# A two-layer decoder on eight cores: attention in 64-row halves with values as weights, retention in four-head tiles, joined shared expert, roots on ScalarE

## The chip, the cores and the metric

One Trainium2 chip, eight of its cores. Every core runs the same program on its own sequence of 128 rows; nothing is exchanged between cores. The metric is the device time of the slowest core in microseconds (us). The engines are TensorE (PE; PEld is its weight load), VectorE (DVE), ScalarE (ACT), GpSimd (POOL) and SyncE (SP, which here only issues transfers).

## The reference

For each sequence x (128 rows of 128) with a context of 120 rows, two decoder layers:

```python
x = x + linear_attention(layernorm(x))                       # 16 heads of 8, elu+1 features, biases
x = x + layernorm_o(cross_attention(ctx, layernorm(x), mask))  # 16 heads of 64, keys: 120 context + 128 own rows
x = x + experts(layernorm(x))       # 32 experts of 64, the best 8 by sigmoid, and a shared expert
x = x + groupnorm(retention(layernorm(x)))  # 8 heads of 128, rope on 64, silu, decay mask, sum over heads
x = x + cross_attention(ctx, layernorm(x))  # 8 heads of 64, rope on the context's keys
x = x + ternary_down(gelu(ternary_up(x)))   # weights become -1, 0, 1 against a mean; both inputs divided by their root mean square
```

In a cross-attention head, with queries q and keys k of 64 numbers and values v: `sim = q @ k.T / 8` over 248 keys, `out = softmax(sim) @ v`, then all heads are joined and projected. All of it is in float32.

## The kernel before, in words

One program per core, written by hand for each engine. Every engine has a block of code that is its order of work; engines wait on semaphores (`wait_ge`) that others raise (`then_inc`). No scheduler changes this order. Where PE has nothing due, its code holds filler matmuls (`keep_warm`, bfloat16, results unused). PSUM has eight banks of 128 x 512 floats, named by number (`bank(b)`).

The weights come in packed tensors (`lin`, `xat0`, `moe`, `down`, `ret`, `xat1`, `ffn`), cut into pieces and issued by SP in the order of need at the start; only the constants `con` go through ACT's queue.

*First stage.* A norm, then linear attention: k and q go through exp, `kv_b` is the sum over rows, `den` its denominators, inverted by DVE. The output projection is added to x and a bias (`resb`, made by POOL) in bank 0.

*A norm* (`statistics`, `moments`, `centre`, `turn`, L800 to L826): DVE takes row statistics (`bn_stats`, `bn_aggr`), adds the epsilon (L809), POOL raises to the power -0.5 (L1325), DVE centres the rows and multiplies the identity by the inverse deviation (`turner`, L826), and one float32 matmul (`turn_h`) scales and transposes. DVE copies the result to `hT`, the input of the stage.

*Cross-attention 0* handles four units of four heads. The products of query and key weights are folded first (`folds`, 16 matmuls into `fold`), so a unit's 512 columns `t` are one set of products with `hT` (`transformed`). The scores are three products of high and low parts in a rounded float32 form (L496); `guard` (L468, L480) is a single rounded product from which DVE takes each row's maximum (L919), multiplies it into a diagonal (L796), and `take_off` (L527, L530 in layer 1) subtracts it in PSUM. ACT takes exponentials (`p_c` for the context's keys, `p_l` for the own rows). `weigh` (L549, L551) has the probabilities as weights and streams 65 columns, 64 of values and one of ones, whose result is the sum. DVE takes the reciprocal and multiplies (`o_n`), PE transposes (`turn`, L562), ACT copies (`o_t`, L1250), PE projects (`project`, L570). The unit's code on PE:

```python
for u in range(units):
    (scores_0, scores_1)[a](u)
    take_off(u)
    if u:
        weigh(u - 1)
```

*Cross-attention 1* has two units and forms queries and keys by projection. Two heads stand in one 128-row tile, and its scores are float32 products of 64-row halves (L511, L514), the two halves of a pair issued one behind the other.

*Experts.* Router logits, a sigmoid on ACT, the best 8 by DVE; four quads of experts in halves of 512 columns (gate and up), weighted by matmuls that spread the router's weights (L669), and the down products (L690 to L696) added in bank 7. The shared expert has two 64-column products of its own and a down product of its own.

*Retention.* For q and k three groups of four projections: `swap` (pairs exchanged), `rot`, `kept`; DVE multiplies by sine and cosine and adds, ACT takes silu, PE forms two heads' scores a bank and, behind DVE's decay, the products with values (L734).

*Ternary weights.* ACT takes absolute values, PE sums them, POOL makes the ternary weights in ten operations of 128 x 512 behind the rest of its work.

*Feed-forward.* The root mean squares are POOL's powers of 0.5 (L141 in the chain is its queue), the gelus ACT's. The last product is scaled by 1/rms and added to the residual in `y`.

## Time and profile before

| | us |
|---|---|
| runs | 115.25, 115.71, 124.9 |
| median | 115.71 |
| profiled execution | its own time is not given |
| its span, slowest core (core 3) | 116.5 |
| spans of cores 0 to 7 | 113.6, 112.2, 116.4, 116.5, 110.1, 113.2, 113.2, 110.4 |
| mean granted clocks of cores 0 to 7 | 0.955, 0.983, 0.915, 0.883, 0.997, 0.980, 0.998, 0.992 |

A span runs from a core's first to its last instruction. A granted clock of 1 is the higher of TensorE's two levels (2.4 GHz). Cores 2 and 3 show the lower clock in the second half of the execution; core 6 has the full clock to the end, and the rows further down are of core 6 where nothing else is said.

### The profile page before, as it was taken

The page shows a single profiled execution, that of the slowest core. Times are in us where ns is not written, and L with a number is a line of the kernel's source. Part 1 is how long each engine was busy: PE and PEld are TensorE (multiplying, and loading weights), DVE is VectorE, ACT ScalarE, POOL GpSimd, SP SyncE. Part 2 cuts the span into 40 slices and gives each one's busy share as a digit, 9 for nine tenths or more (in the row PEclk, how much of TensorE's full clock was granted, in tenths as well). Part 3 has the DMA queues.
Part 4 walks back from the last instruction along what each step waited for, and adds up shares of the span by engine and source line. Part 5 has one row for each costly group of instructions (what it writes and reads, how often), then busy time and mean ns, then how long its engine had stood idle before and what let it go on. Part 6 is the DMA issues. An engine that isn't in the chain of part 4 may idle for free.

```text
span 116.5 us, 2186 instructions; the slowest of 8 cores (110.1 to 116.5 us)
## 1 busy us (share of the span) xinstructions
PE 106.2 (91%) x686; PEld 82.2 (71%) x686; DVE 57.1 (49%) x179; ACT 47.5 (41%) x101; POOL 29.7 (26%) x36
## 2 busy tenths in 40 slices
PE   4863999899999999998999979999999997989980
PEld 1453765887797899958999829949545877974670
DVE  3543174286665413446987254845552683234232
ACT  2205163645465743286772000889111424630110
POOL 0221081200000000159984069923011000002010
PEclk9995558999999999999999999988888888888885
DMA  2899699999999400000000000000000000000000
GB/s 59 113 268 194 186 358 350 323 311 321 365 332 349 194 6 0 0 0 6 0 3 0 0 0 8 0 0 0 0 0 0 6 0 3 0 0 0 6 0 23
DMA packets 2875, 11.01 MB, mean 95 GB/s; under 512 B 440, under 2 KB 1456, under 8 KB 2224
## 3 DMA queue, kind: packets, MB, share of 16 engines
q1 hardware_dynamic: 2720, 10.79, 30.4%
q8 instruction: 6, 0.10, 0.4%
q10 hardware_dynamic: 144, 0.09, 0.3%
q14 instruction: 5, 0.04, 0.1%
HBM read 10.81 MB, written 0.07 MB: 93 GB/s over the span
## 4 chain that ended last, share of the span: by engine, by line
PE 80%; DMA 6%; DVE 4%; issue 3%; SPq 2%; POOLq 1%; POOL 0%; DVEq 0%; ACT 0%; ACTq 0%
PE psum L325 44%; DMA xat_sb<-xat 6%; PE psum L551 5%; PE psum L496 5%; PE psum L549 5%; PE psum L480 3%; PE psum L669 3%; PE psum L570 2%; PE psum L345 2%; PE psum L734 2%; PE psum L527 2%; PE psum L339 1%; PE psum L562 1%; SPq L294 1%; PE psum L468 1%
## 5 line engine op out<-in xcount | busy, mean ns | idle before, releaser
L325 PE MATMUL psum<-warm_b 128*128 128x512 bf16 (+1 forms) x69 | 20.2, 437 | 1.9 <-DVE warm_b L830 1.5
L325 PEld LDWEIGHTS psum<-warm_b 128*128 128x128 bf16 x69 | 7.4, 110 | 9.8 <-issue 8.6
L1325 POOL TENSOR_TENSOR rstd<-ag,half_n 128x1 f32<-128x1 f32 x6 | 3.3, 555 | 42.4 <-DVE ag L809 42.4
L551 PE MATMUL psum<-v_l,p_l 128*128 128x65 f32 x48 | 9.7, 286 | 0.0
L549 PE MATMUL psum<-v_c,p_c 120*128 120x65 f32 x48 | 9.2, 276 | 0.0
L919 DVE TENSOR_REDUCE nmax<-psum 128x4 f32<-128x992 f32 x6 | 7.1, 1190 | 3.4 <-PE psum L480 3.3
L325 PE MATMUL psum<-hT,moe_sb 128*128 128x128 f32 (+1 forms) x68 | 8.3, 278 | 0.0
L549 PEld LDWEIGHTS psum<-v_c,p_c 120*128 120x128 f32 x48 | 8.0, 201 | 0.4
L325 PEld LDWEIGHTS psum<-hT,moe_sb 128*128 128x128 f32 (+1 forms) x68 | 7.8, 189 | 0.1
L551 PEld LDWEIGHTS psum<-v_l,p_l 128*128 128x128 f32 x48 | 7.7, 202 | 0.0
L1145 ACT ACT_TABLE_LOAD x5 | 6.4, 1283 | 2.3 <-DVE v L841 2.3
L796 DVE TENSOR_TENSOR arena<-psum,rows_sb 128x512 f32<-128x512 f32 (+1 forms) x8 | 4.5, 558 | 4.1 <-PE psum L325 3.8
L938 DVE RECIPROCAL rsum<-psum 128x4 f32<-128x4 f32 (+1 forms) x8 | 1.4, 176 | 10.2 <-PE psum L551 10.2
L325 PEld LDWEIGHTS psum<-hT,ret_sb 128*128 128x128 f32 x48 | 5.5, 193 | 0.6 <-issue 0.6
L1341 POOL TENSOR_TENSOR wv_lo<-xat_sb,wv_hi 128x512 fp32r<-128x512 f32 x3 | 3.8, 1267 | 8.0 <-ACT wv_hi L1175 8.0
L325 PE MATMUL psum<-hT,ret_sb 128*128 128x128 f32 x48 | 5.7, 278 | 0.1
L1298 ACT ACTIVATE arena<-psum 64x512 f32<-64x512 f32 x2 | 1.2, 592 | 11.1 <-PE psum L325 11.1
L325 PE MATMUL psum<-xat_sb 64*128 64x128 f32 x32 | 3.9, 377 | 1.8 <-DMA xat_sb<-xat 1.8
L325 PEld LDWEIGHTS psum<-xat_sb 64*128 64x128 f32 x32 | 2.9, 253 | 3.5 <-issue 3.4
L1227 ACT ACTIVATE p_c<-psum,mcol 120x512 f32<-120x512 f32 x4 | 2.8, 688 | 6.3 <-PE psum L527 6.3
L1277 ACT ACTIVATE arena<-psum,con_sb 128x128 f32<-128x128 f32 x16 | 4.5, 361 | 1.1 <-PE psum L325 1.1
L992 DVE SCALAR_TENSOR_TENSOR arena<-psum,con_sb,arena 128x128 f32<-128x128 f32 x16 | 4.7, 342 | 0.3 <-ACT arena L1277 0.3
(231 smaller groups left out, 229.6 us busy)
## 6 DMA issues: line engine op xcount, KB each, us to landing
xat_sb<-xat SPq DMA_DIRECT2D x4, 512.0 KB, 10.3
ret_sb<-ret SPq DMA_DIRECT2D x1, 2048.0 KB, 26.0
xat_sb<-xat SPq DMA_DIRECT2D x1, 1280.0 KB, 13.6
down_sb<-down SPq DMA_DIRECT2D x1, 1152.0 KB, 21.1
moe_sb<-moe SPq DMA_DIRECT2D x1, 1104.0 KB, 15.9
moe_sb<-moe SPq DMA_DIRECT2D x1, 1024.0 KB, 17.9
...
```

The source lines that it names most:

```text
L325: return mm(out, w, m, start=True, stop=True)
L480: last = mm(bank(h)[:, i * KEYS:(i + 1) * KEYS], q, k, start=(a == 1), stop=True, skip_group_check=True)
L496: mm(out, k[:, keys], q[:, u, :], start=(j == 0), stop=False, skip_group_check=True)
L549: mm(out, p_c[u % 2][:, at:at + S], v_c[a][:, 4 * u + j, :], start=(n == 0), stop=False, skip_group_check=True)
L551: last = mm(out, p_l[u % 2][:, at:at + S], v_l[a][:, 4 * u + j, :], start=False, stop=True, skip_group_check=True)
L669: mm(bank(7, D), hw[:, j, i * S:(i + 1) * S], part(down, DOWN, "wd", (4 * j + i) * D, D), start=False, stop=False, skip_group_check=True)
L796: return V.tensor_tensor(out, a, b, ALU.mult)
L919: V.tensor_reduce(split(out, 2), src.rearrange("p b (h k) -> p b h k", h=2), AX_X, ALU.max, negate=True).then_inc(s["at_max"], 1)
L992: V.scalar_tensor_tensor(out=out, in0=up, scalar=b, in1=g, op0=ALU.add, op1=ALU.mult)\
L1145: A(warm[:, at:at + 1], ones_f[0:1, 0:1], func)
L1277: A(si[:, j, i * S:(i + 1) * S], bank(1 + j % 2)[:, i * S:(i + 1) * S], ACT.Silu, bias=vec("bg", 4 * j + i)).then_inc(s["mo_silu"], 1)
L1341: P.tensor_tensor(wv_lo[:, at], part(tile, table, "v", i * BANK, BANK), wv_hi[:, at].bitcast(F32), ALU.subtract).then_inc(s["wv_lo"], 1)
```

## The change

All stages change at once.

- *First stage:* three loads move to ACT's queue; the biases become one row each, added by a matmul with a row of ones; the folded weights go; context keys are projected (`context_keys`) around the output projection; the denominators are inverted by ACT as the exponential of a negative logarithm; the mask's column is made by POOL and PE.
- *Norms:* the epsilon is put into the statistics as a further group, one DVE operation centres and scales, and the turn is a transpose of one pass. The root is ACT's Ln and Exp in four of the norms, Sqrt ahead of the feed-forward and at the end; two stay on POOL.
- *Attention:* both layers have queries and keys in 64-row halves and float32 scores. In `weigh` the values are the weights (64 columns) and the probabilities stream; the two heads of a pair go to the two column halves of one bank, where the result stands transposed already. `sums` forms the denominators with 64 columns of ones, from the added probabilities `p_s` (POOL; in the last unit of layer 0 DVE's `p_t`; in that of layer 1 from both parts). ACT inverts them, DVE multiplies straight into `o_t`. The transposes, their copies, and the column of ones go. In layer 1 the second group's keys are copied by ACT, and the second guard has banks of its own.
- *Experts:* the sigmoid becomes 1/(1 + exp(-x)) (an exponential on ACT, an addition and a reciprocal on DVE); the shared expert's gate and up are one product of 128 columns, and its down product and the biases are one (`tail`).
- *Retention:* the swapped projections go (16 instead of 24); DVE rotates even and odd halves; scores are the sum of 64-row halves (kept) and 32-row tiles, four at a time (rotated); decay takes three operations.
- *Ternary weights:* three DVE operations per matrix instead of ten on POOL together, two of the first in attention 0.
- ACT's table loads are eight instead of five.

```diff
...
-            piece(lin, lin_d, LIN, "wk", "wv", "lin_in")
-            piece(lin, lin_d, LIN, "block", "experts", "block_in")
-            piece(rows, rows_d, ROWS, "bo", "bo", "bo_in")
-            piece(xat0, xat0_d, XAT0, "q0", "k0", "qk0_in")
+            for at in (0, HD):
+                load(mrow8[at:at + 1, :], mask_d, "mask_in")
+            piece(lin, lin_d, LIN, "wo", "experts", "block_in")
             piece(xat0, xat0_d, XAT0, "v", "v", "v0_in")
-            piece(xat0, xat0_d, XAT0, "q1", "k1", "qk1_in")
-            load(mask8[:], mask_d, "mask_in")
-            load(mrow8[:], mask_d.rearrange("k o -> o k"), "mask_in")
+            piece(xat0, xat0_d, XAT0, "q", "q", "q0_in")
...
-                one(bank(b, S), xn[:], turner[:]).then_inc(s["ln_turned"], 1)
+                tr(bank(b, S), xn[:], ident).then_inc(s["ln_turned"], 1)
...
-                    q, k = (part(xat0, XAT0, f"{name}{two}", i * 128, 128) for name in "qk")
-                    for h, half in enumerate(halves):
-                        last = one(bank(5 + h)[:, i * S:(i + 1) * S], q[half, :], k[half, :])
...
+            def context_keys(g):
+                for i in range(4):
+                    last = one(bank(5 + g)[:, i * S2:(i + 1) * S2], part(xat0, XAT0, "k", (4 * g + i) * 128, 128), c0T[:])
+                last.then_inc(s["cx_k0"], 1)
...
+                            last = mm(bank(first + h)[:, i * PADDED:(i + 1) * PADDED], aq_r[half, 2 * u + i, :],
+                                      ak_r[half, 2 * u + i, :], start=(a == 1), stop=True, skip_group_check=True)
...
-                    for i, (out, keys) in enumerate(((bank(b, rows=slice(0, S2)), slice(0, S2)), (bank(b + 1), slice(S2, KEYS)))):
-                        for j, (k, q) in enumerate(((hk_hi, t_lo), (hk_hi, t_hi), (hk_lo, t_hi))):
-                            mm(out, k[:, keys], q[:, u, :], start=(j == 0), stop=False, skip_group_check=True)
-                        if i == 0 and u + 1 < units:
-                            guard(u + 1)
...
+                def sums(u):
+                    n = unit_no(a, u)
+                    if 0 < u < units - 1:
+                        pe.wait_ge(s["at_log"], n)
+                    if u < units - 1:
+                        pe.wait_ge(s["at_added"], added_no(a, u) + 1)
+                        parts = ((p_s, S),)
+                    elif a == 0:
+                        pe.wait_ge(s["at_joined"], 1)
+                        parts = ((p_t, S),)
+                    else:
+                        pe.wait_ge(s["at_probs"], n + 1)
+                        parts = ((p_c[u % 2], S2), (p_l[u % 2], S))
+                    for i, (p, rows_) in enumerate(parts):
+                        for h, half in enumerate(halves):
+                            last = mm(sums_in(a, u)[half, :], ones_f[0:rows_, 0:HD],
+                                      p[0:rows_, 2 * h * S:2 * (h + 1) * S], start=(i == 0), stop=(i == len(parts) - 1),
                                       skip_group_check=True)
+                    last.then_inc(s["at_sums"], 1)
...
-                    for n, j in enumerate(2 * i + h for i in some for h in range(2)):
-                        at = (j % 2 * 2 + j // 2) * S
-                        out = bank(b)[:, n * (HD + 1):(n + 1) * (HD + 1)]
-                        mm(out, p_c[u % 2][:, at:at + S], v_c[a][:, 4 * u + j, :], start=(n == 0), stop=False,
-                           skip_group_check=True)
-                        last = mm(out, p_l[u % 2][:, at:at + S], v_l[a][:, 4 * u + j, :], start=False, stop=True,
-                                  skip_group_check=True)
-                    last.then_inc(s["at_weighed"], 1)
...
+                        for p, v, rows_ in ((p_c, v_c, S2), (p_l, v_l, S)):
+                            for h, half in enumerate(halves):
+                                at = (2 * h + i) * S
+                                last = mm(weighed_in(a, u, i)[half, :], v[a][:, 4 * u + 2 * i + h, :],
+                                          p[u % 2][0:rows_, at:at + S], start=((i == 0 or u == units - 1) and p is p_c),
+                                          stop=(p is p_l), skip_group_check=True)
+                        last.then_inc(s["at_weighed"], 1)
...
-                    for at, p in enumerate(pairs):
-                        last = tr(bank(b)[:, at * S:(at + 1) * S], o_n[:, p // 2, p % 2 * 128:(p % 2 + 1) * 128], ident)
...
+                        last = mm(projected_in(a), o_t[:, p, :], part(w, table, "o", p * D, D), start=(a == 0 and p == 0),
...
-                    last = one(bank(b + j % 2, S, slice(0, EI)), part(moe, MOE, name + "_s"), hT[:])
+                    last = one(bank(b + j % 2, S), part(moe, MOE, "wg_s", 0, 2 * EI), hT[:])
...
-            mm(bank(7, D), hid_s[:], part(down, DOWN, "wd_s")[0:EI, :], start=False, stop=False, skip_group_check=True)
-            mm(bank(7, D), w_f[:], part(down, DOWN, "bd")[0:3 * E, :], start=False, stop=False, skip_group_check=True)
+            mm(bank(7, D), tail[:], part(down, DOWN, "rest"), start=False, stop=False, skip_group_check=True)
...
-                for b, name in enumerate(("swap", "rot", "kept")):
-                    for p in range(4):
-                        last = one(bank(first + b)[:, p * S:(p + 1) * S], part(ret, RET, f"{kind}_{name}", p * 128, 128),
-                                   hT[:])
-                    last.then_inc(s["re_" + kind], 1)
+            for b, name in ((1, "q_rot"), (6, "k_rot"), (2, "q_kept"), (3, "k_kept")):
+                for p in range(4):
+                    last = one(bank(b)[:, p * S:(p + 1) * S], part(ret, RET, name, p * 128, 128), hT[:])
+                last.then_inc(s["re_" + name], 1)
...
+                return mm(bank(SCORES[h], S), tile[0][rows_, i, :], tile[1][rows_, i, :], start=first,
+                          stop=False, skip_group_check=True)
...
+            def rotated_scores(g):
+                for odd in range(2):
+                    for i in range(4):
+                        last = mm(bank(SCORES[4 * g + i], S), r_rot[0][32 * i:32 * i + 32, 2 * odd + g, :],
+                                  r_rot[1][32 * i:32 * i + 32, 2 * odd + g, :], start=False, stop=(odd == 1),
+                                  skip_group_check=True)
...
-                return V.tensor_scalar(ag[:, 2:3], ag[:, 1:2], eps, None, ALU.add)
...
-                V.tensor_scalar(turner[:], ident, factor, None, ALU.mult).then_inc(s["ln_norm"], 1)
+                V.tensor_scalar(xn[:], src, ag[:, 0:1], factor, ALU.subtract, ALU.mult).then_inc(s["ln_norm"], 1)
...
+            V.memset(st[0][:, 8:9], D * EPS)
...
-                V.reciprocal(den[:, h], bank(1, 2 * S)[:, S:][:, h]).then_inc(s["v_link"], 1)
-                links[0] += 1
...
-                    link(V.reciprocal(r, o[:, :, HD:HD + 1].rearrange("p h o -> p (h o)")))
-                    out = o_n[:, u, some[0] * 128:(some[0] + len(some)) * 128]
-                    mul(split(out, n), o[:, :, 0:HD], each(r, HD)).then_inc(s["at_normed"], 1)
...
+                        mul(o_t[:, 2 * u + i, :], weighed_in(a, u, i), inverse[:, i * S:(i + 1) * S])                            .then_inc(s["at_normed"], 1)
...
+            link(V.tensor_scalar(rep[:], rep[:], 1.0, None, ALU.add))
+            link(V.reciprocal(aff[:], rep[:]))
...
+                V.tensor_tensor(t_rot[i][:, even], t_cos[i][:, even], t_sin[i][:, odd], ALU.subtract)
...
+            for group, first, h, n in ((1, 2, 0, 4), (2, 6, 4, 2), (2, 0, 6, 2)):
+                dve.wait_ge(s["re_a"], group)
+                mul(split(r_a[:, h * S:(h + n) * S], n), split(psum[:, first * BANK:(first + n) * BANK], n)[:, :, 0:S],
+                    wide(row("decay"), n)).then_inc(s["re_ad"], 1)
...
+            def root(k):
+                act.wait_ge(s["ln_var"], k + 1)
+                A(ln_of[:], ag[:, 1:2], ACT.Ln).then_inc(s["ln_log"], 1)
+                act.wait_ge(s["ln_log"], k - OUTNORM + 1)
+                A(rstd[:, 0:1], ln_of[:], ACT.Exp, scale=-0.5).then_inc(s["ln_rstd"], 1)
...
+            for tile, src, (lo, hi), done in ((lin, lin_d, (LIN["wk"][0], sum(LIN["wv"])), "lin_in"),
+                                              (lin, lin_d, (LIN["block"][0], sum(LIN["block"])), "groups_in"),
+                                              (xat0, xat0_d, (XAT0["k"][0], sum(XAT0["k"])), "k0_in")):
+                act.dma_start(tile[:, lo:hi], src[:, lo:hi]).then_inc(s[done], 16)
...
+            A(den[:], bank(1, 2 * S)[:, S:], ACT.Ln).then_inc(s["la_log"], 1)
+            act.wait_ge(s["la_log"], 1)
+            A(den[:], den[:], ACT.Exp, scale=-1.0).then_inc(s["la_inv"], 1)
...
+                    A(ln_sum[:], sums_in(a, u), ACT.Ln).then_inc(s["at_log"], 1)
...
+                    A(inverse[:], ln_sum[:], ACT.Exp, scale=-1.0).then_inc(s["at_inverse"], 1)
...
+            load_table(ACT.Sqrt)
+            act.wait_ge(s["ln_var"], FEED + 1)
+            A(rms[:, 0:2], ag[:, 1:3], ACT.Sqrt).then_inc(s["ff_root"], 1)
+            load_table(ACT.Gelu)
...
+            A(tsum[:, 1:2], bank(4, 1), ACT.Sqrt).then_inc(s["ff_rms"], 1)
...
+                    P.tensor_tensor(p_s[:], p_c[u % 2][:], p_l[u % 2][:], ALU.add).then_inc(s["at_added"], 1)
...
+                        V.scalar_tensor_tensor(out=t_gt[i][:], in0=w, scalar=thr[:, i:i + 1], in1=w, op0=ALU.is_gt,
+                                               op1=ALU.subtract).then_inc(s["te_above"], 1)
...
-                P.tensor_scalar(gt, w, thr[:, i:i + 1], None, ALU.is_gt).then_inc(s["te_gt"], 1)
-                P.tensor_scalar(lt, w, thr_n[:, i:i + 1], None, ALU.is_lt).then_inc(s["te_lt"], 1)
...
-            P.tensor_tensor(rms[:, 0:2], ag[:, 1:3], half_p[:], ALU.pow).then_inc(s["ff_root"], 1)
-            pool.wait_ge(s["ff_rms"], 1)
-            P.tensor_tensor(tsum[:, 1:2], tsum[:, 0:1], half_p[:, 0:1], ALU.pow).then_inc(s["ff_root"], 1)
...
```

How the instructions stand on PE in a middle unit of attention 0 (before: `t_hi`, `hk_hi` are rounded columns of a unit and keys; after: `aq`, `ak` the float32 queries and keys, `aq_r`, `ak_r` their rounded copies). Before:

```order
L468 MATMUL psum<-mrow,ones_b 128x2x120 x2
L480 MATMUL psum<-hk_hi,t_hi 128x248 x4
L496 MATMUL psum<-t_lo,hk_hi 128x512
L496 MATMUL psum<-t_hi,hk_hi 128x512
L496 MATMUL psum<-t_hi,hk_lo 128x512
L527 MATMUL psum<-diag,ones_r 120x512
L527 MATMUL psum<-diag,ones_r 128x512
L549 MATMUL psum<-v_c,p_c 128x65
L551 MATMUL psum<-v_l,p_l 128x65
```

After:

```order
L506 MATMUL psum<-aq,ak 120x128 x2
L509 MATMUL psum<-aq,ak 128x128 x2
L485 MATMUL psum<-mrow,ones_b 128x2x120 x2
L489 MATMUL psum<-ak_r,aq_r 128x256 x4
L520 MATMUL psum<-diag,ones_r 128x512 x2
L564 MATMUL psum<-p_c,v_c 64x128 x2
L564 MATMUL psum<-p_l,v_l 64x128 x2
L541 MATMUL psum<-p_s,ones_f 64x256 x2
```

The long three-product scores became pairs of short ones, the products with values became pairs of 64 x 128, and a pair of 256-column sums stands behind them.

On PE in the first stage, from the context's transpose on. Before:

```order
L376 MATMUL psum<-con_sb,cn 128x120
L335 MATMUL psum<-resb,con_sb 128x128
L325 MATMUL psum<-xat_sb 128x128 x4
L325 MATMUL psum<-v,k_f 128x129
L325 MATMUL psum<-xat_sb 128x128 x4
L339 MATMUL psum<-q_f,kv_b 128x128
L325 MATMUL psum<-q_f,kv_b 128x128
L325 MATMUL psum<-xat_sb,c0T 120x512
L339 MATMUL psum<-lin_sb,o_T 128x128
```

After:

```order
L394 MATMUL psum<-con_sb,cn 128x120
L345 MATMUL psum<-x_sb,con_sb 128x128
L349 MATMUL psum<-bias_sb,ones_f 128x128
L335 MATMUL psum<-warm_b 128x512
L335 MATMUL psum<-warm_b 128x128
L335 MATMUL psum<-v,k_f 128x129
...
L353 MATMUL psum<-q_f,kv_b 128x128
L335 MATMUL psum<-q_f,kv_b 128x128
L335 MATMUL psum<-ones_b,mrow 120x1
L335 MATMUL psum<-c0T,xat_sb 128x120 x4
L353 MATMUL psum<-lin_sb,o_T 128x128
```

The folded products (`xat_sb` alone) ahead of the linear attention's own products became filler, and keys of the context moved in front of the output projection.

## Rows read from the trace of the kernel before

**Rows 1.** Windows of core 6; columns: us, busy (instructions) by engine, clock, DMA, GB/s.

```profile
0.00:21.27 21.27, 16.79 (x72) 10.75 (x73) 8.56 (x46) 6.86 (x15) 5.22 (x11) 1.00 0.89 244
21.27:47.66 26.39, 26.39 (x185) 22.88 (x186) 12.87 (x23) 14.18 (x27) 0.87 (x2) 1.00 0.64 215
47.66:67.06 19.40, 19.08 (x158) 16.85 (x158) 12.68 (x46) 10.51 (x28) 11.94 (x11) 1.00 0.00 1
67.06:82.26 15.20, 13.96 (x97) 10.75 (x96) 8.31 (x18) 7.97 (x13) 9.44 (x8) 1.00 0.01 2
82.26:88.46 6.20, 6.05 (x29) 2.39 (x26) 3.82 (x20) 0.58 (x3) 0.57 (x1) 1.00 0.00 0
88.46:102.63 14.17, 12.86 (x111) 10.89 (x112) 6.72 (x15) 6.77 (x15) 0.46 (x1) 1.00 0.01 2
102.63:113.20 10.57, 7.06 (x43) 4.39 (x41) 3.51 (x15) 0.77 (x2) 1.24 (x2) 0.98 0.03 8
```

**Rows 2.** Timeline of PE on core 6, first combined weights; last column: idle before.

```profile
11.88 1.23 PE L325 MATMUL psum<-xat_sb 64*128 64x128 f32 x8 [1.45 <-DMA xat_sb<-xat]
```

**Rows 3.** Timeline of DVE on core 6, statistics of the first stage's sum.

```profile
17.95 0.30 DVE L800 BATCH_NORM_STATS2 st<-psum 128x6 f32<-128x128 f32 x1 [0.47 <-PE psum L339]
```

**Rows 4.** Timeline of DVE on core 4, the same statistics.

```profile
14.86 0.28 DVE L800 BATCH_NORM_STATS2 st<-psum 128x6 f32<-128x128 f32 x1
```

**Rows 5.** Chain of core 6 in attention of layer 0: start, us, what.

```profile
29.76 0.46 PE psum L527 x2
...
33.21 0.22 PE psum L551 x2
...
34.77 0.75 PE psum L496 x3
...
35.83 0.66 PE psum L480 x4
...
40.80 0.46 PE psum L527 x2
```

**Rows 6.** Timeline of PE on core 6, 64-row scores of attention in layer 1.

```profile
92.05 0.39 PE L514 MATMUL psum<-fold 64*128 64x128 f32 x4
92.27 0.39 PE L511 MATMUL psum<-fold 64*120 64x128 f32 x4
```

**Rows 7.** Groups by form on core 6: busy us, mean ns, idle before.

```profile
L551 PE MATMUL psum<-v_l,p_l 128*128 128x65 f32 x48 | 9.3, 275 | 0.0
...
L551 PEld LDWEIGHTS psum<-v_l,p_l 128*128 128x128 f32 x48 | 7.3, 191 | 0.0
L919 DVE TENSOR_REDUCE nmax<-psum 128x4 f32<-128x992 f32 x6 | 7.1, 1190 | 3.0 <-PE psum L480 2.9
...
L1341 POOL TENSOR_TENSOR wv_lo<-xat_sb,wv_hi 128x512 fp32r<-128x512 f32 x3 | 3.8, 1270 | 7.0 <-ACT wv_hi L1175 7.0
```

**Rows 8.** Chain of core 6, norm ahead of retention.

```profile
67.75 0.17 DVE ag L809
...
68.05 0.57 POOL rstd L1325
```

**Rows 9.** Timeline of ACT on core 6, around the group norm.

```profile
80.35 1.28 ACT L1145 ACT_TABLE_LOAD   x1
81.65 0.20 ACT L1145 ACTIVATE warm<-ones_f 1x1 f32<-1x1 f32 x1
83.70 0.31 ACT L1307 ACTIVATE gln<-gvar,epsc 128x16 f32<-128x16 f32 x1 [1.85 <-DVE gvar L1083]
84.10 0.22 ACT L1309 ACTIVATE grs<-gln 128x16 f32<-128x16 f32 x1
```

**Rows 10.** Chain of core 6 in retention.

```profile
70.27 4.72 PE psum L325 x40
...
75.08 0.70 DVE arena L796
...
80.29 1.79 PE psum L734 x16
```

772 lines of the change are left out of this document (387 added, 385 removed).

## The prediction, as put on record

> **What bounds the kernel now.** I read the table of cores first: span and granted clock differ by core. Cores 2 and 3 take 116.4 and 116.5 us at clocks of 0.915 and 0.883, core 6 takes 113.2 at 0.998, so I work on core 6. The profile gives no time of the execution beside its span; the two lower runs, 115.25 and 115.71 (the latter is the median), are 2.0 and 2.5 above core 6's span. I take 113.2 + 2.3 = 115.5 as the time that the sum starts from, 0.2 below the median.
>
> Then the windows, cut at seven handoffs [rows 1]. Matmuls fill 79% of the first stretch (21.27 us) and all of the second: attention of layer 0, 26.39, where PE has no free time. The third (its output norm and the experts, 19.40) and the fourth (norm and retention, 15.20) are nearly full, though part of that is filler. The fifth (group norm, 6.20) is a chain of small steps on VectorE and ScalarE, all filler on PE. The sixth (attention of layer 1, 14.17) is 91% full, the last (10.57) 67%. DMA is 89% busy in the first stretch, 64% in the second, then idle. So: transfers and a chain until 21.3, PE until 82, small steps, PE again, small steps.
>
> The groups by form, the chain and the timelines of single engines give the prices.
>
> **The change, part by part.** Times are from the start of a stretch unless they are clock times.
>
> *First stage, 21.27.* PE stands 1.45 us before the first combined query-key weights, waiting for their DMA [rows 2]. Those 16 matmuls go; eight of context keys and fillers come. Core 6 has the sum of this stage at 17.95, core 4, whose transfers ended earlier, at 14.86 [rows 3, 4]. The change moves three loads to ScalarE's DMA queue, loads keys ahead of queries, and replaces 128 copies of the biases by one row. I take 14.2: core 4's 14.86, less 0.66 for the combined matmuls and for a reciprocal that becomes a logarithm and an exponential, at the prices of [rows 9]. Its ends are 16.3 (core 6, gaining only its 1.45 of waiting) and 12.9 (core 4, gaining 2 us). The norm behind it took 21.27 - 17.95 = 3.32; it loses an add and a two-pass turn: 2.8. New first query: 17.0, **-4.3** (ends -1.5 and -5.5).
>
> *Attention 0, 26.39.* A unit of four heads costs PE four kinds of work today: scores, 2 x 0.7 to 0.75, and guard 0.66 [rows 5]; mask 0.31 and subtraction of the maxima 0.46 between them; eight products with values at 0.22 each [rows 5]: 1.45 + 0.97 + 0.46 + 1.76 = 4.6. The changed unit has four pairs of 64-row score matmuls. Attention 1 runs that form already, and a pair starts 0.22 after the one before it: 92.05 to 92.27 [rows 6], 0.88 in all. Guard in 64-row halves 0.4 (half of 0.66, widened for 256 columns), mask 0.2, subtraction 0.46. Eight products become four pairs in column halves, 0.88 if the two of a pair run together as row halves do. New sums, two halves of 256 columns: 0.43 by the same pace. About three switches of shape at 0.1 (the first group of attention 1 takes 0.32, to 92.05). Together 3.55 or so.
> The first subtraction ended at 29.76 + 0.46 = 30.22, the fourth at 40.80 + 0.46 = 41.26 [rows 5]: 8.95 to the first, 11.05 between them, 6.39 behind. To the first: 16 combined queries and a correction on VectorE give way to 16 projections and two copies each, 7.95. Between: the first step is VectorE's (a maximum of 1.19 [rows 7], a multiply of 0.70 [rows 10], 0.26 of handoffs: 2.15), the others PE's, 3.6 and 3.25: 9.0. Behind: the transposes and their copies go, sums, logarithm, exponential and a multiply come, and VectorE has ternary steps between: 6.0. New 22.95, **-3.45**. POOL's addition of the two parts of the probabilities, 1.27 by its nearest row [rows 7], lies beside PE's products; without that cover each of three costs up to 0.4.
>
> *Output norm, experts, 19.40.* Two norms lose an add (0.17 and its handoff) and their two-pass turn, two roots go from POOL (0.57 [rows 8]) to a pair on ScalarE (83.70 to 84.32, 0.62 [rows 9]), and a residual addition leaves POOL: -1.2. The joined shared expert saves five matmuls or so, 0.6; two VectorE operations in the router cost 0.3 of it. **-1.5**. PE is nearly full here; had the norms no gain it would be -0.3, the other end is -2.2.
>
> *Norm and retention, 15.20.* The norm: -0.5. In retention 16 projections stand where 24 did, at 4.72 / 40 per record [rows 10] about 1.9 less. VectorE's two chains start earlier, with two half-width additions instead of one; an operation of 512 columns takes 0.70 [rows 10]. k is ready at 6.3, rotated scores end at 7.9, decay takes three steps instead of four, the eight last products end at 9.9 (today two scores-and-products stretches end at 82.08 [rows 10]). I have 10.1 for 11.99: -1.9. **-2.4**; if the four 32-row tiles did not run together, +1.0 to +2.6 on that; if they do and VectorE is not late, another -0.5.
>
> *Group norm, 6.20.* An add and POOL's root go: **-0.4** (0 to -0.8).
>
> *Attention 1, 14.17.* The second half of the keys is copied by ScalarE, and the second guard has banks of its own, so VectorE reaches its second maximum without waiting for the first scores. Guard ready at 4.0, VectorE's two maxima and multiplies to 6.2, second subtraction 7.05, exponentials 8.3, sums 9.5, second products 10.5, inverse 10.75, multiplies 11.4, projection 11.95: 12.0, **-2.2** (-0.5 to -3).
>
> *Feed norm, feed-forward, end, 10.57.* Two POOL roots at 0.57 [rows 8] become one ScalarE operation each, at some 0.2 [rows 9]; the second reads its bank directly, so a copy goes. -0.5, -0.1 for the turn, -0.45: **-1.05**. Three loads of function tables stand here, two of them new, 1.28 each [rows 9]. By my timetable the first ends 0.55 before its root, the second 0.95 before the first gelu, the third begins behind the last gelu and is 0.3 late at most. Behind all covers lost: +2.6.
>
> The ternary steps that leave POOL (11.94 of its busy time in the third stretch, off the path [rows 1]) are six on VectorE; two kinds stand in attention 0, where it is half idle, the last two behind the experts' multiplies. I cost them nothing; uncovered, 0.7 each, two of them.
>
> Sum: -4.3 - 3.45 - 1.5 - 2.4 - 0.4 - 2.2 - 1.05 = **-15.3**. Span 97.9, time **100.2 us**, 13% less.
>
> **A rule against it.** Today's products with values load 128 columns of weights in 0.191 us and multiply in 0.275, and a record still follows another every 0.11 (0.22 per two) [rows 5, 7]: load and multiply overlap there although they use the same rows. Now the rule, of the Trainium skill (TensorE: Matmul & The Clock Gate, Part 3: Packing small matmuls — row/col tiling): a weight load overlaps running matmuls only where its row group is another one. The column halves of one pair share their rows, so by the rule their loads would stand in the open; the trace disagrees for full tiles, and no run here shows it for halves. By the rule the sum would be the last rival's; by the rows it is the 100.2 above.
>
> **The rivals.**
> *Column halves run one behind the other.* For: no row shows two matmuls side by side in the same rows. Against: row halves do run side by side [rows 6]. It costs 0.88 + 0.43 in each of four units of attention 0, less what VectorE's wait in the first step hides: +3.9; in attention 1, two units, +2.3. 106.4 us.
> *The first stage stays bound by its transfers.* For: DMA is 89% busy there [rows 1], bytes fall by some 6% only (by the sizes of the tensors), and the same program had its sum at 14.86 or 17.95 by core [rows 3, 4]. Against: 1.45 of waiting goes with the combined weights. First sum at 16.2: +2.0, 102.2 us.
> *Table loads surface.* For: eight loads stand where five did, 1.28 each [rows 9], and each waits behind ScalarE's last work. Against: the operation behind a load began 0.02 after its end [rows 9]. If each switch cost twice a load, +0.8 before the feed root, +0.4 at the gelus, +1.4 at the last root: 102.8 us. The Trainium skill (ScalarE: Activation LUTs, What ACT_TABLE_LOAD costs) puts a drain of 1.38 us behind each load; the row of 0.02 speaks against it.
> *Loads of the half matmuls in the open: slower than before.* Place: 48 products and 14 sums of both attentions. If each half waited for its own load, it would cost load and multiply, 0.191 + 0.275 for a record [rows 7], two records each, where my sum has half of 0.22 or 0.43: about +0.5 for a product and +0.6 for a sum, 31.8 in all, of which two thirds are on the path: +21, 121 us. It decides from +0.25 per half matmul on, where 62 of them give back all 15.3. Against: the loads that overlap today. The rule above is this case.
>
> **How the numbers follow.** Forecast 0.60; halves in turn 0.16; first stage late 0.10; tables 0.10; loads in the open 0.04. The low end, 96.5, is the sum with the first stage at its better end (-1.2) and 2.5 from retention, attention 1 and the norms at theirs. The high end, 106.5, takes in the three rivals up to 106.4. A measurement of this kernel tells about 2% from no change: 113.4 and 118.0. Faster by over 2% needs less than 13 of the 15.3 to be lost: 0.95 (all but the last rival, with 0.01 for several at once); within 2% 0.02; slower 0.03.
>
> **What would show it right or wrong.** On an undisturbed core: first query at about 17.0; the statistics behind attention 0 about 23 later; the four half products of one pair of heads 0.44 apart from the next four (0.9 if in turn); the sums 0.43 (0.86); the first statistics behind the experts at 57.9, the means behind retention at 70.7, those behind attention 1 at 88.4; the last stretch 9.5, with no ScalarE operation starting over 0.2 behind a table load. It is wrong if the first stretch stays above 19, attention 0 above 25.5, or retention above 11.5; wrong in kind if VectorE or ScalarE, and not PE, ends the units of attention 0.

## The result and the profile after

The changed kernel takes **105.69 us** (median of 6 runs, 104.78 to 113.33) against 115.79 for the kernel before, timed in turn: ratio **0.912, interval 0.906 to 0.918**. Forecast were 100.2, range 96.5 to 106.5. The profiled run took 105.07. In some runs several cores stay at a granted clock of 0.84 to 0.93 from attention 0 or a later stage on, which lifts the medians of e5, e6, e7, e8 and e12 below to 105 to 113; so stages are read from cores at full clock, ratios and the time of e12 from runs without such cores, and e11, beside which nearly all runs of the kernel before were slowed like that, has no ratio.

The table of cores gives spans from 98.8 us (core 4, clock 1.000) to 103.5 (core 5, 0.944). The windows of core 4, cut at the same seven handoffs as [rows 1] (columns: us, busy of PE, PE loads, VectorE, ScalarE, POOL with instructions, granted clock, DMA share, GB/s):

```profile
0.00:15.82 15.82, 12.98 (x61) 7.80 (x62) 7.36 (x41) 6.82 (x17) 4.01 (x13) 1.00 0.80 209
15.82:38.75 22.93, 22.58 (x236) 17.88 (x236) 15.31 (x28) 15.06 (x31) 6.77 (x7) 1.00 0.88 291
38.75:57.00 18.25, 17.04 (x146) 15.44 (x146) 13.81 (x45) 11.81 (x33) 3.56 (x3) 1.00 0.01 2
57.00:69.93 12.93, 12.59 (x112) 9.07 (x111) 6.70 (x17) 7.21 (x13) 1.73 (x2) 1.00 0.00 0
69.93:75.66 5.73, 5.50 (x28) 2.30 (x25) 3.54 (x18) 0.98 (x5) 0.00 (x0) 1.00 0.00 0
75.66:89.33 13.67, 12.45 (x118) 9.54 (x119) 5.51 (x11) 8.07 (x18) 1.73 (x2) 1.00 0.01 4
89.33:98.80 9.47, 6.34 (x40) 4.17 (x38) 3.22 (x13) 3.99 (x8) 0.00 (x0) 1.00 0.03 8
```

The same cuts on core 5, the slowest (the rows left out are within 0.03 of core 4's length):

```profile
0.00:18.87 18.87, 16.33 (x61) 10.14 (x62) 7.38 (x41) 6.42 (x16) 3.59 (x12) 0.82 0.85 240
...
41.80:61.67 19.87, 18.67 (x146) 17.07 (x146) 13.89 (x45) 11.88 (x33) 3.55 (x3) 0.91 0.01 1
...
94.03:103.50 9.47, 6.35 (x40) 4.17 (x38) 3.22 (x13) 3.99 (x8) 0.00 (x0) 0.93 0.03 8
```

| stretch | before, core 6 | predicted | core 4 | core 5 |
|---|---|---|---|---|
| first stage | 21.27 | 17.0 | 15.82 | 18.87 |
| attention 0 | 26.39 | 22.95 | 22.93 | 22.93 |
| output norm, experts | 19.40 | 17.9 | 18.25 | 19.87 |
| norm, retention | 15.20 | 12.8 | 12.93 | 12.93 |
| group norm | 6.20 | 5.8 | 5.73 | 5.73 |
| attention 1 | 14.17 | 12.0 | 13.67 | 13.70 |
| feed, end | 10.57 | 9.5 | 9.47 | 9.47 |
| span | 113.20 | 97.9 | 98.8 | 103.5 |

Core 4 missed the predicted span by 0.9: attention 1 is 1.7 late, the first stage 1.2 early, and the other errors add up to 0.4 late. Core 5 has the same instructions as core 4, yet is 4.7 longer, 3.05 in the first stretch and 1.62 in the third, whose clocks are 0.82 and 0.91 (the last reads 0.93 and is as long as on core 4). The page's 40 slices (2.6 us each) show where the clock fell on core 5:

```profile
PEclk9999557999999999996699999999999999999997
```

It is at the lower of its two levels (0.5 of 2.4 GHz, 1.2) from about 10 to 16 us, and in part of 47 to 52. The first stage was slowed so on 6 of the 8 cores of this execution, the experts on 4 (1, 2, 5, 7). What PE did ahead of each fall, in the timeline of PE on core 5 (last column: idle time before):

```profile
7.23 0.46 PE L387 MATMUL psum<-lin_sb,hT 128*128 128x128 f32 x2 [1.07 <-DMA bias_sb<-bias]
...
44.92 0.59 PE L335 MATMUL psum<-warm_b 128*128 128x512 bf16 x2
46.17 0.30 PE L365 MATMUL psum<-con_sb,xn 128*128 128x128 f32 x1 [0.65 <-DVE xn L825]
47.01 0.38 PE L353 MATMUL psum<-moe_sb,hT 128*128 128x32 f32 x2 [0.54 <-DVE hT L983]
```

PE stood still for 1.07 us, and for 0.65 and 0.54, and then ran thin float32 products (32 to 128 columns, where a filler has 512). The kernel before, in the timeline of PE on its core 6, a product of the linear attention first and then the place in the experts:

```profile
14.93 0.79 PE L339 MATMUL psum<-q_f,kv_b 128*128 128x128 f32 x2
...
50.39 1.89 PE L325 MATMUL psum<-warm_b 128*128 128x512 bf16 x8
...
53.05 0.38 PE L339 MATMUL psum<-moe_sb,hT 128*128 128x32 f32 x2 [0.32 <-DVE hT L980]
```

The same product on its core 4:

```profile
12.12 0.49 PE L339 MATMUL psum<-q_f,kv_b 128*128 128x128 f32 x2
```

In the experts it has eight fillers ahead of the turn, where the change leaves two, and the clock fell there on none of its cores. In the first stage it was slow too, and I had not seen it. The product takes 0.79 on core 3 as well, where the clock column reads 0.50 from 10 to 18 us; so core 6 ran its first stage at the low level although its column reads 1.00 there [rows 1]. Five of the eight cores of the kernel before (0, 1, 3, 5, 6) show 0.79. In the changed kernel this product takes 0.46 on core 4 and 0.77 on core 5. Below, its duration tells whether a core's first stage was slow.

The column halves, in the timeline of PE on core 4 (start, us, a middle unit of attention 0):

```profile
26.22 0.39 PE L564 MATMUL psum<-p_l,v_l 128*64 128x128 f32 x4
26.44 0.39 PE L564 MATMUL psum<-p_c,v_c 120*64 120x128 f32 x4
26.66 0.39 PE L564 MATMUL psum<-p_l,v_l 128*64 128x128 f32 x4
26.88 0.60 PE L541 MATMUL psum<-p_s,ones_f 128*64 128x256 f32 x4
```

Four half products follow the four before them after 0.22 us (two pairs of records), and the sums took 0.43 in the chain: the two halves of a pair run side by side.

ScalarE on core 4 at the end, with two of its eight table loads:

```profile
90.49 1.28 ACT L1156 ACT_TABLE_LOAD   x1
91.78 0.20 ACT L1156 ACTIVATE warm<-ones_f 1x1 f32<-1x1 f32 x1
...
94.27 1.28 ACT L1156 ACT_TABLE_LOAD   x1
95.56 0.20 ACT L1156 ACTIVATE warm<-ones_f 1x1 f32<-1x1 f32 x1
95.67 0.14 ACT L1375 ACTIVATE tsum<-psum 128x1 f32<-128x1 f32 x1
```

The operation behind a load starts 0.01 after its end (0.02 in [rows 9]).

### The profile page after: what moved, and what is told of

Read it like the earlier page. It is cut to its first block, busy times and chain, and to the rows that moved or that the text cites. A ratio compares the mean times of both kernels' runs of the same rounds, so it can differ in the third digit from the quotient of the medians.

```text
span 103.5 us, 2301 instructions; the slowest of 8 cores (98.8 to 103.5 us)
## 1 busy us (share of the span) xinstructions
PE 94.5 (91%) x732; PEld 70.2 (68%) x732; DVE 55.5 (54%) x170; ACT 54.0 (52%) x122; POOL 17.8 (17%) x26
## 4 chain that ended last, share of the span: by engine, by line
PE 68%; DVE 10%; issue 6%; ACT 6%; DMA 5%; SPq 1%; DVEq 1%; ACTq 0%
PE psum L335 37%; DMA bias_sb<-bias 5%; PE psum L564 4%; PE psum L520 3%; PE psum L506 3%; PE psum L509 2%; PE psum L489 2%; PE psum L741 2%; PE psum L353 2%; PE psum L573 2%; PE psum L659 2%; PE psum L359 2%; DVE o_t L804 2%; PE psum L541 2%; DVE t_lt L897 1%
## 5 line engine op out<-in xcount | busy, mean ns | idle before, releaser
L335 PE MATMUL psum<-warm_b 128*128 128x512 bf16 (+2 forms) x65 | 18.6, 417 | 2.1 <-DVE warm_b L829 1.5
L335 PE MATMUL psum<-hT,moe_sb 128*128 128x128 f32 x66 | 9.6, 312 | 0.0
L335 PEld LDWEIGHTS psum<-hT,moe_sb 128*128 128x128 f32 x66 | 9.2, 226 | 0.0
L1427 POOL TENSOR_TENSOR p_s<-p_c,p_l 128x512 f32<-128x512 f32 x4 | 5.1, 1276 | 16.7 <-ACT p_l L1257 13.1
L335 PEld LDWEIGHTS psum<-hT,xat_sb 128*128 128x128 f32 x48 | 5.6, 191 | 1.4 <-issue 1.3
L335 PE MATMUL psum<-hT,xat_sb 128*128 128x128 f32 x48 | 6.1, 280 | 0.2 <-DVE hT L1120 0.2
L564 PE MATMUL psum<-p_c,v_c 120*64 120x128 f32 x48 | 5.0, 281 | 0.3 <-DVE o_t L804 0.2
L506 PE MATMUL psum<-aq,ak 64*120 64x128 f32 x48 | 5.2, 289 | 0.0
L564 PE MATMUL psum<-p_l,v_l 128*64 128x128 f32 x48 | 4.8, 272 | 0.0
L509 PE MATMUL psum<-aq,ak 64*128 64x128 f32 x48 | 4.7, 272 | 0.0
## 6 DMA issues: line engine op xcount, KB each, us to landing
moe_sb<-moe SPq DMA_DIRECT2D x1, 1104.0 KB, 15.2
rows_sb<-rows SPq DMA_DIRECT2D x1, 568.0 KB, 10.5
```

Source lines behind the costliest of these rows:

```text
L335: return mm(out, w, m, start=True, stop=True)
L506: mm(bank(b + h, rows=slice(0, S2))[:, i * S:(i + 1) * S], ak[half, p, 0:S2], aq[half, p, :], start=(i == 0), stop=False, skip_group_check ...
L509: mm(bank(b + h)[:, (2 + i) * S:(3 + i) * S], ak[half, p, S2:KEYS], aq[half, p, :], start=False, stop=False, skip_group_check=True)
L564: last = mm(weighed_in(a, u, i)[half, :], v[a][:, 4 * u + 2 * i + h, :], p[u % 2][0:rows_, at:at + S], start=((i == 0 or u == units - 1) a ...
L1427: P.tensor_tensor(p_s[:], p_c[u % 2][:], p_l[u % 2][:], ALU.add).then_inc(s["at_added"], 1)
```

## The experiments

Two theories stood at first for the 4.7 us between cores: **A**, the clock falls because the change left PE idle ahead of thin float32 work, so fillers there cure it; **B**, the fall belongs to the chip and fillers only cost time. Stages are compared from one VectorE statistics to the next (us, cores at full clock; retention ends at its handoff in the windows, feed at the start of the last VectorE operation):

| | attention 0 | output norm | experts | retention | attention 1 | feed |
|---|---|---|---|---|---|---|
| before | 29.7 | 2.16 | 17.24 | 15.2 | 17.48 | 8.29 |
| changed | 25.9 | 1.81 | 16.43 (18.06 with the fall) | 12.93 | 16.52 | 7.20 |

**e1, fillers ahead of and behind the turn of the experts' norm (7 instead of 2).**

```
-            keep_warm(2 * BANK, 1)
+            keep_warm(5 * BANK, 1)
             turn_h(EXPERTS, 0)
+            keep_warm(2 * BANK, 1)
```

> Seven filler matmuls of 512 columns stand around the turn of the norm ahead of the experts instead of two (five before it, two behind). In the changed kernel PE is idle there for 0.65 and 0.54 us, and on four of eight cores the granted clock then drops to the lower level for about 3 us inside the experts (19.9 us for output norm and experts on cores 1, 2, 5 and 7, 18.25 on the others). Theory A, the idle time ahead brings the drop: granted clock 1.00 from 42 to 53 us on all or nearly all cores, the stretch 18.2 to 18.4 on all of them, ratio to the kernel before 0.90 (1 to 1.6 us less than the changed kernel where it has the slowest core). Theory B, the drop has nothing to do with the idle time: still three to five cores with the lower clock there, ratio 0.912 as for the changed kernel. If the filler itself is late, the stretch is longer by 0.1 to 0.2 on every core.

Median 106.41, before 114.74 on that chip, ratio 0.928 (0.926 to 0.930). Experts took 16.43 on all eight cores: the second fall is gone. The first stage was slow on 7 of 8, so the slowest core still had it and the time did not drop. On this chip all versions of e1 to e4 also show a stretch at a granted clock of 0.81 to 0.83 around attention 0 (26.6 to 28.6 instead of 25.9 in e1 to e3), so their times are compared with each other only.

**e2, fillers in the first stage (4 instead of 1).**

```
             turn_h(LINEAR, 0)
-            keep_warm(BANK, 6)
+            keep_warm(4 * BANK, 6)
             pe.wait_ge(s["lin_in"], 16)
```

> Four filler matmuls instead of one between the turn of the first norm and the first products of the linear attention, where PE is idle for 0.4 to 1.2 us in the changed kernel until the projection weights, the biases or DVE's copy are there. On six of its eight cores the clock is at its lower level for about 6 us from 8 to 10 us on, and the first stage's statistics stand at 15.0 to 16.1 us there, against 12.9 and 13.0 on the two others. Theory A, the idle time ahead brings the drop: clock 1.00 on most cores up to 16 us, statistics at 12.9 to 13.9 on these, 2 us less on the slowest core, ratio about 0.895. Theory B, it has nothing to do with it: six of eight cores or so at the lower clock as before, ratio 0.912.

103.99 (102.62 to 104.29), on the chip of e1. The first stage's statistics came at 12.6 to 13.7 on all eight cores, where e1 had 14.9 to 16.6 on its seven. One core had the second fall. The first is the dearer: 2 to 3 us.

**e3, both (the edits of e1 and e2).**

> Both fillers. Theory A: spans of all cores near that of core 4 of the changed kernel (98.8), slowest core 99 to 100.5, ratio 0.875 to 0.885. Theory B: ratio 0.912 and spans spread from 99 to 103.5.

102.69, ratio 0.895 (0.893 to 0.897); the expected 0.875 to 0.885 had not counted the stretch at 0.81. Neither fall on any core. Theory A stands in that fillers cure both falls. Fillers shorten the idle time and are work themselves; which of the two does it was not separated.

**e4, the two column halves one behind the other (all products of half 0, then all of half 1).**

```
-                    for i in range(2):
-                        for p, v, rows_ in ((p_c, v_c, S2), (p_l, v_l, S)):
-                            for h, half in enumerate(halves):
+                    for h, half in enumerate(halves):
+                        for i in range(2):
+                            for p, v, rows_ in ((p_c, v_c, S2), (p_l, v_l, S)):
```

> The products of probabilities with values in the changed kernel, the same eight per unit, but all four of the upper column half first and then the four of the lower, so that only one neighbouring pair of the eight lies in different halves. Theory A, two column halves run side by side (four records every 0.22 us in the changed kernel): a unit's products take 7 steps of 0.22 instead of 4, 0.66 more; attention 0 longer by 1.5 to 2.6 (four units, less what VectorE's first step hides), attention 1 by 1.0 to 1.3, ratio 0.935 to 0.945. Theory B, halves share their rows and run in turn anyway: no difference, ratio 0.912.

109.19, 5.2 above e2 on the same chip, but less than half of it is the order: the first stage was slow on 7 of 8 cores, on two of them (1 and 7, the slowest) from the start on, with statistics at 17.2 and 17.5; the second fall stood on 2. Attention 0 took 28.3 to 28.6 on cores 0 to 3, against 26.6 to 26.7 there in e2: 1.6 to 2.0 more (2.0 to 3.0 on cores 4 to 7, which are longer at the lower clock in both); attention 1 only 0.2 more, since ScalarE's logarithms and inverses end it. PE's timeline of core 0 in the same unit:

```profile
26.47 0.44 PE L564 MATMUL psum<-p_l,v_l 128*64 128x128 f32 x2
26.74 0.49 PE L564 MATMUL psum<-p_c,v_c 120*64 120x128 f32 x4
27.00 0.49 PE L564 MATMUL psum<-p_l,v_l 128*64 128x128 f32 x4
27.32 0.31 PE L564 MATMUL psum<-p_c,v_c 120*64 120x128 f32 x1
27.32 0.49 PE L541 MATMUL psum<-p_s,ones_f 128*64 128x256 f32 x1
```

The halves did not run wholly in turn: at 26.74 and 27.00 four records still stand in one step, and at 27.32 a sum for half 0 runs beside the last products of half 1. In the records of this unit half 1 starts 0.58 behind half 0, ahead of the last records of half 0, so that the products take twelve steps of some 0.13 where sixteen would be a strict order and eight the order of the change. The halves behave like two streams which overtake each other as far as their order allows, so the penalty is about half of what a strict order would cost.

The next four carry both fillers, so e3 is their base. They ask what else the miss of 0.9 on core 4 holds.

**e5, attention 1's tail: sums of unit 0 ahead of its products, from both parts, and an inverse tile for each unit.**

```
-                    if u < units - 1:
+                    if u < units - 1 and a == 0:
...
+                    if u and a == 1:
+                        sums(u - 1)
...
-                    if n:
-                        act.wait_ge(s["at_normed"], pair_no(a, 2 * u))
+                    if n >= 2:
+                        act.wait_ge(s["at_normed"], 2 * (n - 1))
...
-            added(1)
```

> With both fillers of the run before them. In attention 1 the first unit's sums are taken from both parts of the probabilities (no addition by POOL) and stand ahead of its products with values, and the inverses have two tiles, so that the second inverse doesn't wait for the first one's multiply. Theory A, ScalarE's chain (exponentials, logarithm, exponential, twice) ends attention 1, not PE: in the changed kernel its two inverses end at 87.56, 2.8 us behind the last exponential; now the first starts as soon as the exponentials are done, the last ends about 0.4 earlier, and attention 1 (statistics behind the group norm to statistics behind attention 1, 16.5 us) is 0.3 to 0.5 shorter. Theory B, PE ends it: 0.44 more of sums make it 0.2 longer. Ratio 0.89 or 0.897 against 0.895 for the fillers alone.

Attention 1 took 16.60, 0.08 more: my theory fell. ScalarE's timeline, first the changed kernel (core 4), then e5 (core 0):

```profile
85.44 0.38 ACT L1265 ACTIVATE ln_sum<-psum 128x256 f32<-128x256 f32 x1 [0.68 <-PE psum L541]
85.92 0.42 ACT L1269 ACTIVATE inverse<-ln_sum 128x256 f32<-128x256 f32 x1
86.42 0.38 ACT L1265 ACTIVATE ln_sum<-psum 128x256 f32<-128x256 f32 x1
87.14 0.42 ACT L1269 ACTIVATE inverse<-ln_sum 128x256 f32<-128x256 f32 x1 [0.34 <-DVE o_t L804]
```

```profile
84.79 0.38 ACT L1269 ACTIVATE ln_sum<-psum 128x256 f32<-128x256 f32 x1
85.27 0.42 ACT L1273 ACTIVATE inverse<-ln_sum 128x256 f32<-128x256 f32 x1
86.54 0.38 ACT L1269 ACTIVATE ln_sum<-psum 128x256 f32<-128x256 f32 x1 [0.85 <-PE psum L541]
87.01 0.42 ACT L1273 ACTIVATE inverse<-ln_sum 128x256 f32<-128x256 f32 x1
```

The wait of 0.34 for the shared inverse tile is gone, but the sums of the second part (four records, 0.44 on PE) now delay the second unit's sums, and the second logarithm waits 0.85 for PE.

**e6, the norms' roots back on POOL.** The four calls root(OUTNORM), root(EXPERTS), root(RETENTION), root(XATT1) and the two table loads around the third leave ScalarE; POOL calls its own root at those places.

> With both fillers. The four roots that the change gave to ScalarE (output norm, experts, retention, attention 1) go back to POOL's power, with two table loads of ScalarE less; the epsilon in the statistics, the joined centring and scaling and the one-pass turn stay. Theory A, the root's engine is worth little (in the changed kernel DVE waits 0.70 behind its aggregate where ScalarE takes the root, 0.80 where POOL does): 0.1 us a norm, 0.4 us in all, ratio 0.898. Theory B, moving the roots is what shortened the norms (0.5 to 0.6 us each): 2 us more, ratio 0.912.

Output norm 1.91, experts 16.77, retention 13.03, attention 1 16.60 on its six cores at full clock: +0.10, +0.33, +0.10, +0.08. So ScalarE's pair gains 0.1 for a norm. The 0.33 holds something else: VectorE's operation on the router's scores took 0.68 here, 0.18 in the changed kernel; e12 comes back to it.

**e7, the three loads that had gone to ScalarE's DMA queue back on SP's** (piece(lin, "wk", "wv"), piece(lin, "block") and piece(xat0, "k") issued by SP).

> With both fillers. The three loads that the change gave to ScalarE's queue (projection weights, block, context keys) go back to SP's queue, behind x, context, biases and mask. Theory A, the second queue starts them earlier: the projection weights land 0.8 to 1.5 us later than now, so do the first stage's statistics (13.0 to 13.6 with the fillers), ratio 0.902 to 0.908, and PE's longer idle time may bring the lower clock back on some cores. Theory B, the transfers are bound by their bytes whichever queue issues them: statistics at 13.0 to 13.6, ratio 0.895.

First statistics 12.73 to 14.47 on the eight cores, mean 13.43; e3 13.26, and e8 on the same chip 13.28. One core fell to the low level late in the first stage even with fillers (14.47); without it the mean is 13.28 too, so the move gained nothing that shows. One core had attention 0 1.05 late.

**e8, attention 1's second guard behind the first scores, where it stood before.**

```
-                    if u + 1 < units and a == 0:
+                    if u + 1 < units:
...
-                if a == 1:
-                    guard(1)
```

> With both fillers. In attention 1 the second unit's guard stands behind the first unit's scores again, as before the change, instead of ahead of them. Theory A, the changed order brings nothing there, since VectorE's two maxima and diagonals and PE's scores behind ScalarE's copies of the second keys end within 0.5 us of each other: attention 1 the same within 0.15 us. Theory B, the earlier guard is worth what my working gave it, 0.8 us: attention 1 0.6 to 0.9 longer.

Attention 1: 16.25, **0.27 less**, which neither theory had. In the changed kernel PE waits 0.47 for ScalarE's copy of the second keys, and the first scores stand behind that wait:

```profile
79.78 0.50 PE L489 MATMUL psum<-ak_r,aq_r 64*128 64x256 f32 x4 [0.47 <-ACT ak L1278]
80.09 0.41 PE L506 MATMUL psum<-aq,ak 64*120 64x128 f32 x4
```

In e8 the scores fill that time. The earlier guard, from which I had forecast a gain, cost one.

**e9, fillers of e3, guard of e8 and two inverse tiles without e5's sums; e10, the changed kernel once more, on the same chip.**

> Both fillers, attention 1's second guard behind the first unit's scores as before the change (measured 0.27 shorter), and two tiles for the inverses in both attentions, so that the second inverse of attention 1 doesn't wait 0.33 us for the first one's multiply; the sums stay as in the change. Theory A, with PE's own sums unchanged ScalarE's last inverse ends attention 1: 16.25 less 0.2 to 0.33, 15.92 to 16.05 from the statistics behind the group norm to those behind attention 1; attention 0 25.7 to 25.9; undisturbed cores at 97.9 to 98.9, ratio 0.88 to 0.89. Theory B, the wait for the multiply was not the last one there: 16.25, as with the later guard alone.

> The changed kernel itself on the same chip, to count its cores at the lower clock once more and to stand beside the run above: theory A (idle time of PE ahead of the first products and of the experts brings the lower clock) five to eight cores with it at 8 to 16 us, two to five inside the experts, ratio 0.91 to 0.92; theory B (the counts so far were chance) none to two of each.

| | median (us) | ratio to before | first stage slow | second fall |
|---|---|---|---|---|
| e9 | 100.68 (100.32 to 100.95) | 0.876 (0.873 to 0.879) | 0 of 8 | 0 of 8 |
| e10 | 105.00 (104.69 to 106.14) | 0.916 (0.912 to 0.921) | 4 of 8 | 4 of 8 |

All spans of e9's profiled run lie between 98.1 and 99.0, at clocks of 0.993 or more. Attention 1 took 16.01. The chain's tail on its core 4 has both pairs of ScalarE behind each other without a gap for VectorE:

```profile
85.16 0.39 ACT ln_sum L1264
...
85.64 0.42 ACT inverse L1268
...
86.14 0.39 ACT ln_sum L1264
...
86.62 0.42 ACT inverse L1268
```

Of the 4.3 us between e10 and e9, 0.5 is this; the rest is the clock.

**e11 and e12: POOL beside VectorE.** The two norms ahead of the experts took 1 us more than their term. Its turn, on VectorE of core 4 in the changed kernel, and POOL at that time:

```profile
41.85 1.12 DVE L825 TENSOR_SCALAR xn<-res,ag,rstd 128x128 f32<-128x128 f32 x1 [0.70 <-ACT rstd L1163]
```

```profile
40.54 2.36 POOL L1436 TENSOR_TENSOR kx<-kx,rows_sb 128x480 f32<-128x480 f32 x2 [7.48 <-ACT kx L1300]
```

The same instruction takes 0.35 in the next norm. Here it ends at 42.97, 0.07 behind POOL's end (42.90). In the kernel before, POOL did a root and a residual addition first, and its products began behind the start of VectorE's turn; the change takes both from POOL. (e6 put back the root alone: 1.14 again.) There another operation of VectorE was held, behind the router, on core 6:

```profile
54.48 1.00 DVE L1009 TENSOR_TENSOR wn<-aff,rep 128x32 f32<-128x32 f32 x1
```

It ends at 55.48, 0.05 behind POOL's third operation on the keys (54.23 to 55.43); in the changed kernel it takes 0.19. So the change moved a collision which the kernel before had elsewhere. e11 is e9 with POOL's products held until the turn is done; e12 is e11 with two fillers ahead of the turn instead of five:

```
+            pool.wait_ge(s["ln_norm"], EXPERTS)
             for i, name in ((0, "cosX"), (1, "sinX")):
```

> The run of both fillers, later guard and two inverse tiles, and POOL's three operations on the context's keys (1.2 us each) wait until VectorE has centred and scaled the rows ahead of the experts; in the changed kernel the first two stand beside it (40.54 to 42.90), and that operation takes 1.12 us where its four like take 0.35. Theory A, POOL's work beside it stretches it: 0.35 there too, the stretch from the experts' statistics to retention's 15.65 to 15.75 instead of 16.44, 0.7 to 0.8 less on every core, ratio 0.868 to 0.870. Theory B, it is long for another reason (ScalarE reads PSUM beside it, or its place behind the router's constants): 1.12 stays, the stretch stays 16.44, ratio 0.8756; and if the keys are late for ScalarE's rounding behind the experts, the last norms are longer.

> The run before it with two filler matmuls ahead of the turn, as in the change, instead of five (two still stand behind it). There VectorE's operation fell to 0.35, but the turn began at 43.93, 0.75 behind its input, since the five fillers began at 42.85. Theory A, the fillers took back what POOL's wait gave: the turn 0.1 behind its input, the stretch from the experts' statistics to retention's 15.65 to 15.75 instead of 16.23, a median 0.4 to 0.6 below 100.57, and with less idle time of PE the lower clock stays away from the experts. Theory B, the shorter filler brings the lower clock back on some cores: 17.3 on these, and the median no lower.

In e11 the turn on VectorE took 0.35 again, but experts only fell to 16.23, by 0.21: PE was still in its fillers. VectorE's turn, then PE, on core 4 of e11:

```profile
42.83 0.35 DVE L824 TENSOR_SCALAR xn<-res,ag,rstd 128x128 f32<-128x128 f32 x1 [0.70 <-ACT rstd L1162]
```

```profile
42.85 1.24 PE L335 MATMUL psum<-warm_b 128*128 128x512 bf16 x5
43.93 0.27 PE L365 MATMUL psum<-con_sb,xn 128*128 128x128 f32 x1
```

The five fillers (1.24 us) are too many once VectorE's operation takes 0.35. In e12 PE turned at 42.22, 0.49 behind the start of the operation on VectorE, and experts took 16.02. Both runs had been expected at 15.65 to 15.75. POOL's products now met the next VectorE operation, on the router's scores (0.18 in the changed kernel), POOL's row first:

```profile
42.28 2.35 POOL L1436 TENSOR_TENSOR kx<-kx,rows_sb 128x480 f32<-128x480 f32 x2 [9.34 <-DVE xn L824]
```

```profile
43.84 0.82 DVE L1007 TENSOR_SCALAR rep<-rep 128x32 f32<-128x32 f32 x1 [0.92 <-ACT rep L1307]
```

Its end, 44.66, is again POOL's (44.63) within 0.03. From the statistics to the first expert product e12 took 4.44 (5.22 in the changed kernel), from there to the next statistics 13.39 (13.03): 0.36 of the 0.78 gained was lost again. e11's median is 100.57. e12 took 100.06, 100.09 and 100.64, ratio **0.868** (0.859 to 0.878): the fastest version, by a little. No core of either has a fall.

## Why the prediction was right and where it was wrong

The sign and the range held; the size missed by 5.5 us, 105.69 against 100.2. That the range held is luck: its high end, 106.5, was set by the rivals up to 106.4, and none of them is what came. On core 5, which ends last, 1.9 of it are in the first stage, 2.0 in the output norm and experts, 1.7 in attention 1; 0.6 is the median over the profiled run, and 0.7 came back, because the run lies 1.57 above its slowest span and I had taken 2.3.

**The step that failed first: "core 4, whose transfers ended earlier".** I took core 6 as undisturbed, by its 0.998, and explained its 17.95 against core 4's 14.86 by transfers. Half of it was: the first combined weights ran at 11.88 and 10.36, 1.5 apart. From there to the statistics core 6 needed 6.07 and core 4 4.50, and these 1.6 are PE's low level. So the 14.2 that I put in the sum is the changed stage at full clock, on a kernel whose stage mostly is not at full clock, and the clock had neither a term nor a rival. At full clock the stage is better than 14.2: 12.85 on core 4, 12.5 to 14.0 in the runs with fillers, near the better of my ends (12.9; the late end was mis-added, 17.95 less 1.45 being 16.5 and not 16.3, and no bound of the range hangs on it). At the low level it is 14.8 to 16.6 (17.5 when low from the start). The rival of the late transfers, 16.2, fell: e2 and e3 have the same transfers, and full clock brings the statistics to 13.7 at the latest. On core 4 the change took 110.1 to 98.8, a gain of 11.3 where the sum had 15.3.

**Fillers at no cost.** In the experts the change leaves two of eight fillers, and the sum has no term for their removal. It made a fall that the kernel before does not show. What the profiled executions show together: without added fillers the first stage is slow on 24 of 32 cores (changed, e1, e4, e10), with them on 1 of 72 (e7); the second fall is on 11 of 32 cores with two fillers (changed, e2, e4, e10), on none of 60 with seven (four cores at 0.84 left out) and none of 8 with two ahead of the turn and two behind (e12, where VectorE's shorter operation also shortens the wait). The slow first stage costs 2 to 3 us, the second fall 1.63.

**Attention 0, -3.45.** Right in each part within 0.2: 7.92 to the end of the first subtraction (7.95), 9.21 to that of the fourth (9.0), 5.80 behind (6.0). The rival of halves in turn was wrong in fact, and too dear as priced: e4 asked for turns in the products (the sums stayed paired) and cost 1.6 to 2.0 and 0.2, where I had 3.9 and 2.3 with the sums. The rival of loads in the open, 121 us, fell: they stay covered (a group of L564 loads has a mean of 135 ns, its products 281). The Trainium skill (TensorE: Matmul & The Clock Gate, Part 3: Packing small matmuls — row/col tiling) has a load overlap only in another row group; here records of the same rows stand 0.11 apart, for column halves now as for full tiles before, and the measurement decides.

**Output norm and experts, -1.5.** 18.25 for 17.9 on core 4, with two errors: from the first statistics to the first expert product 5.22 for 4.2, and experts 13.03 for 13.7. The first is a collision that I had not costed: with the root and the addition gone from POOL, its products start just ahead of VectorE's turn, and VectorE waits for their end (+0.77). e11 and e12 show that it goes with POOL's start; what a later start gained was 0.2 to 0.4, as the next wait takes the rest. The second fits the collision that went from behind the router (1.00 to 0.19): a hold of 0.64 there cost 0.36 in e12, one of 0.50 cost 0.22 in e6, so one of 0.81 cost some 0.5 by estimate; no run put it back alone.

**Roots on ScalarE.** The mechanism was right, its size small: 0.1 for a norm (e6). The output norm's 2.16 became 1.81, so most of that is the dropped add and the other edits.

**Norm and retention, -2.4; group norm, -0.4; end, -1.05.** 12.93 (12.8), 5.73 (5.8) and 9.47 (9.5). The four 32-row tiles ran together (sixteen records in 0.73). The rival of table loads, 102.8, fell: only the last load stands on the chain, and the root behind it began 0.17 behind the end of its sum on PE (95.50). The ternary steps on VectorE cost nothing, but only just: the chain runs through the last one, which ended as the experts' products did, at 57.0.

**Attention 1, -2.2: wrong.** It got -0.5 (13.67). Two steps of my timetable failed. The second guard as early as possible was to free VectorE and end the second subtraction at 7.05; it ended at 7.91 (before 7.96), as PE's scores waited behind the guard for ScalarE's copy (e8: 0.27). And I put the sums at 9.5 and the second inverse at 10.75; it ended at 11.90, since the sums end at 9.6 for unit 0 and 10.5 for unit 1, and ScalarE does two logarithms and two inverses in series, 2.12 us with a wait for VectorE in it. e9 wins 0.5 of this. How the remaining 1.2 divides between PE's order and ScalarE's series was not settled: e5's cure of the one cost as much on the other.
